# Indirect DMAs of GpSimd issued one by one instead of in bursts, in a two-layer cross-attention and mixture-of-experts kernel

**Trace summary.** One profiled execution on the slowest core, in us unless ns is written; L12 is line 12 of the kernel. 1 busy time (PEld: TensorE's weight loads), 2 busy tenths in 40 slices (PEclk: granted clock), 3 DMA queues, 4 the chain that ended last, 5 costly groups with the idle time before them and its releaser, 6 DMA issues.

```text
span 474.4 us, 10837 instructions
## 1 busy us (share of the span) xinstructions
PE 408.5 (86%) x3660; PEld 318.3 (67%) x3660; DVE 307.1 (65%) x881; ACT 259.6 (55%) x556; POOL 284.4 (60%) x538
## 2 busy tenths in 40 slices
PE   4868879999999967946997997789896999999996
PEld 3746556766677746735875786678684877887774
DVE  3655966888988844726632444276678695969664
ACT  1223455777777833514564587248667458374552
POOL 7795788777975355376287030737287644384552
PEclk9997987999999995976999899979999798999999
DMA  8900054000040003010533211102200000000000
GB/s 213 350 12 0 1 169 128 3 3 3 2 167 6 3 34 96 17 51 22 148 105 112 72 40 39 48 18 61 62 24 11 1 0 3 22 2 23 0 23 23
DMA packets 27229, 25.11 MB, mean 53 GB/s; under 512 B 2779, under 2 KB 24283, under 8 KB 26843
## 3 DMA queue, kind: packets, MB, share of 16 engines
q1 hardware_dynamic: 24840, 20.09, 13.6%
q0 software_dynamic: 2048, 4.20, 2.8%
q10 hardware_dynamic: 288, 0.14, 0.1%
HBM read 14.32 MB, written 10.09 MB: 51 GB/s over the span
## 4 chain that ended last, share of the span: by engine, by line
PE 60%; POOL 11%; DVE 9%; another core or an unknown queue 8%; issue 5%; ACT 3%; DMA 2%; POOLq 0%; SPq 0%; DVEq 0%; ACTq 0%
PE PS L2219 7%; PE PS L1960 4%; PE PS L2045 4%; PE PS L2206 4%; PE PS L2047 4%; PE PS L2046 4%; PE PS L1949 3%; PE PS L2099 3%; PE PS L2097 3%; PE PS L2098 3%; PE PS L1954 3%; PE PS L1994 3%; PE PS L1922 3%; PE PS L1937 2%
## 5 line engine op out<-in xcount | busy, mean ns | idle before, releaser
L931 POOL TENSOR_TENSOR HLO<-work,HHI 128x512 fp32r<-128x512 f32 x39 | 50.1, 1290 | 41.0 <-ACT HHI L1156 41.0
L1514 DVE TENSOR_TENSOR work<-PS,work 128x256 f32<-128x256 f32 x69 | 29.2, 423 | 47.3 <-ACT work L1112 33.6
L1112 ACT ACTIVATE work<-PS 128x256 f32<-128x256 f32 x69 | 26.4, 385 | 51.0 <-PE PS L2099 33.2
L2219 PE MATMUL PS<-W0D,work 128*128 (+1 forms) x276 | 46.3, 294 | 7.1 <-ACT work L1118 4.9
L876 POOL DMA_INDIRECT RAW<-YS,POS x32 | 30.7, 960 | 29.3 <-DMA YS<-YB 21.1
L1381 DVE TENSOR_REDUCE nmax<-PS 128x4 f32<-128x512 f32 x64 | 42.2, 683 | 9.4 <-PE PS L1922 9.2
L2219 PEld LDWEIGHTS PS<-W0D,work 128*128 128x128 f32 x276 | 39.6, 207 | 9.0 <-issue 8.1
L2206 PE MATMUL PS<-identf,work 128*128 128x128 f32 x138 | 28.9, 294 | 17.6 <-ACT work L1118 16.2
L988 ACT ACTIVATE EX<-PS 128x512 f32<-128x512 f32 x64 | 35.1, 604 | 13.1 <-PE PS L1937 12.9
L1163 ACT ACTIVATE work<-PS 128x512 f32<-128x512 f32 x40 | 23.9, 597 | 32.1 <-PE PS L2047 31.7
L2206 PEld LDWEIGHTS PS<-identf,work 128*128 128x128 f32 x138 | 18.8, 152 | 26.9 <-issue 17.8
(11 more groups left out here) (374 smaller groups left out, 1211.9 us busy)
## 6 DMA issues: line engine op xcount, KB each, us to landing
XB<-XS SPq DMA_DIRECT2D x11, 256.0 KB
YS<-YB SPq DMA_DIRECT2D x11, 256.0 KB
RAW<-in_first_gate_up_dram SPq DMA_DIRECT2D x1, 2304.0 KB, 12.5
XS<-XB SPq DMA_DIRECT2D x2, 960.0 KB, 5.4
W0D<-in_first_down_dram SPq DMA_DIRECT2D x1, 1152.0 KB, 14.8
X<-in_x_dram SPq DMA_DIRECT2D x4, 256.0 KB, 6.1
XS<-XB SPq DMA_DIRECT2D x1, 1024.0 KB, 6.9
out_dram<-X SPq DMA_DIRECT2D x3, 256.0 KB, 2.0
```

Of the source, the lines that this page charges most:

```text
L931: pool.tensor_tensor(HLO[k % LAG][:], HH[k % 2][:], HHI[k % LAG][:].bitcast(F32), ALU.subtract).then_inc(m_sem["lo"], 1)
L1514: dve.tensor_tensor(HMU[u % 3], PS[:, UNIT_BANKS[u % 3], F0:2 * F0], SGU[u % 2], ALU.mult).then_inc(u_sem["mul"], 1)
L2219: ins = pe.matmul(y, HTU[u % 2][:, c * P:(c + 1) * P], weights_of(u, W0D, 2 * D, c * D, D), start=(c == 0), stop=(c == 1))
```

**Starting point.**

| | before |
|---|---|
| timed runs | 438.3 us median (432.77 to 439.48, 3 runs) |
| profiled execution, first to last instruction | 474.4 us |
| TensorE busy | 408.5 us (86%), mean granted clock 0.930 |
| VectorE busy | 307.1 us (65%) |
| GpSimd busy | 284.4 us (60%) |
| ScalarE busy | 259.6 us (55%) |
| chain that ended last | TensorE 60%, GpSimd 11%, VectorE 9%, "another core or an unknown queue" 8%, issue 5% |
| indirect DMAs | 32 scatters (L859), 32 gathers (L876), 960 to 992 ns each |

**Computes.**

```python
x = x + tanh(g_xattn[0]) * L0_xattn(layernorm(x), ctx)       # strided attention
x = x + tanh(g_ffn[0])   * L0_ffn(layernorm(x))              # attention, then experts
x = x + tanh(g_xattn[1]) * L1_xattn(layernorm(x), ctx)       # attention both ways
x = x + tanh(g_ffn[1])   * L1_ffn(layernorm(x))              # 16 experts, all computed

# the experts of L0_ffn
logits = h2 @ router_w                                       # 8 experts
topw, topi = top_k(softmax(logits), 2)
topw = softmax(topw)
shared = swiglu(h2, sh_gate, sh_up, sh_down)
eout = einsum('etf,efd->etd', silu(gate) * up, e_down)       # gate, up: of each expert
spec = einsum('etd,te->td', eout, combine)                   # combine: topw at topi
return X + (shared + spec)
```

**Patch.** GpSimd's order is written anew. Before, the scatters and gathers stood in runs of up to thirteen or more with nothing between them. Now a half piece of weight splitting stands between any two of the first scatters, and behind those a new step `spaced`, which makes GpSimd wait until VectorE has finished a given unit (`u_sem["mul"]`, units counted from 1). The root for group 3's tokens (`scale:3`) moves ahead between the second and third scatter, and the last gathers move to later pauses. The order of the other engines is not changed, nor is any operation.

```diff
 POOL_ORDER = {
-    0: "scatter:0 scatter:0 scatter:0 scatter:0 scatter:0 scatter:0 scatter:0 scatter:0 high_weights:0 scale:3 low_weights:0 "
-       "high_weights:1 scatter:1 scatter:1 scatter:1 scatter:1 scatter:1 scatter:1 scatter:1 scatter:1 scatter:1 scatter:1 scatter:1 "
-       "scatter:1 scatter:1 scatter:1 scatter:1 scatter:1 low_weights:1 high_weights:2 low_weights:2 high_weights:3 low_weights:3 "
-       "high_weights:4 scatter:2 scatter:2 scatter:2 low_weights:4 high_weights:5 scatter:2 scatter:2 scatter:2 low_weights:5 "
-       "high_weights:6 scatter:2 low_weights:6 high_weights:7 scatter:2 low_weights:7 high_weights:8 low_weights:8 gather:0 gather:0 "
-       "gather:0 gather:0 gather:0 gather:0 gather:0 gather:0 root_before:0 bias:0 gather:1 gather:1 gather:1 gather:1 gather:1 gather:1 "
-       "gather:1 gather:1 gather:2 root_behind:0 gather:2 gather:2 root_before:1 low_matched:0 gather:2 bias:1 gather:2 gather:2 "
-       "gather:2 gather:2 gather:3 gather:3 gather:3 root_before:2 gather:3",
-    2: "gather:3",
-    3: "gather:3 gather:3 gather:3 root_behind:1",
+    0: "scatter:0 scatter:0 scale:3 scatter:0 high_weights:0 scatter:0 low_weights:0 scatter:0 high_weights:1 scatter:0 "
+       "low_weights:1 scatter:0 high_weights:2 scatter:0 low_weights:2 scatter:1 high_weights:3 scatter:1 low_weights:3 "
+       "scatter:1 high_weights:4 scatter:1 low_weights:4 scatter:1 high_weights:5 scatter:1 low_weights:5 scatter:1 "
+       "high_weights:6 scatter:1 low_weights:6 scatter:1 high_weights:7 scatter:1 low_weights:7 scatter:1 high_weights:8 "
+       "scatter:1 low_weights:8 scatter:1 spaced:0 scatter:1 spaced:1 scatter:1 spaced:2 scatter:1 spaced:3 scatter:2 spaced:4 "
+       "scatter:2 spaced:5 scatter:2 spaced:6 scatter:2 spaced:7 scatter:2 spaced:8 scatter:2 spaced:9 scatter:2 spaced:10 "
+       "scatter:2 spaced:11 gather:0 spaced:12 gather:0 spaced:13 gather:0 spaced:14 gather:0 spaced:15 gather:0 spaced:16 "
+       "gather:0 spaced:17 gather:0 spaced:18 gather:0 root_before:0 bias:0 spaced:19 gather:1 spaced:20 gather:1 spaced:21 "
+       "gather:1 spaced:22 gather:1 spaced:23 gather:1 spaced:24 gather:1 spaced:25 gather:1 root_behind:0 spaced:26 gather:1 "
+       "root_before:1 low_matched:0 bias:1 spaced:27 gather:2 spaced:28 gather:2 spaced:29 gather:2 spaced:30 gather:2 spaced:31 "
+       "gather:2 spaced:32 gather:2 spaced:33 gather:2 spaced:34 gather:2 root_before:2 gather:3 gather:3",
+    1: "gather:3",
+    2: "gather:3 gather:3",
+    3: "gather:3 root_behind:1",
+    4: "gather:3 gather:3",
     5: "bias:2",
...
+PACE = (20, 21, 22, 23, 24, 25, 26, 27, 28, 29, 30, 32, 33, 34, 35, 36, 37, 38, 39, 52, 53, 54, 55, 56, 57, 58, 58, 59, 60, 61, 62, 63, 64, 65, 66)
...
+            def spaced(i):
+
+                pool.wait_ge(u_sem["mul"], PACE[i])
+
...
-                "gather": gather, "root_before": root_before, "bias": bias, "root_behind": root_behind, "low_matched": low_matched})
+                "gather": gather, "spaced": spaced, "root_before": root_before, "bias": bias, "root_behind": root_behind, "low_matched": low_matched})
```

**Forecast.** The prediction took TensorE to bound the kernel over the units wherever nothing holds it. Added costs of plus 20 us and minus 9 for the bursts gave plus 11, hence 449 us, from 426 to 460.

**After the run.** Slower: a run takes 7.5% more time than it did.

| | before | after |
|---|---|---|
| timed runs, median | 438.2 us | 468.5 us (467.91 to 470.18, 4 runs) |
| ratio | | 1.075, 95% interval 1.068 to 1.081 |
| profiled execution, span | 474.4 us | 466.3 us (its own time 468.1) |

The change makes the kernel 30.3 us slower. The span of the profile fell at the same time, because the profiled execution of before was 36 us longer than the median of the timed ones, and that of after is not.

A forecast was written before the change was run, and what follows sets the result against it.

The forecast's parts named there:

- nine microseconds given back: TensorE's idle time during GpSimd's bursts of indirect DMAs, 25.5 us in the profile: a third counted as removed, minus 9 us.
- The scatters of set 0 and of set 1: GpSimd's first eight and next sixteen scatters: root chain and half pieces put between delay them, plus 5 and plus 8 us.
- Gathers of groups 1 and 2: GpSimd's paced gathers for these groups: they end right before VectorE reads them, plus 3 us.
- The last gathers: On the end's path: they go behind the second root (3.0 us) and another 1.28 us subtraction, plus 4 us.

**Why the prediction was too low.**

The prediction was 449 us, from 426 to 460, most likely slower; measured were 468.5. The direction was right, and the time lies outside the range. The main cause of the 30.3 us is that data come late: the new order puts other work of GpSimd in front of indirect DMAs that had little slack or none. With the new order of the scatters alone the kernel took 454.0 us against 436.2, with that of the gathers alone 451.2. Of the 19.5 us that the prediction was short, 9 are time that it took off for the bursts and 10 the gathers of groups 1 and 2; the scatters make up 4.8, and the last gathers cost 2.5 less than predicted. These add up to 21.3, as the parts, measured one by one, come to 2 us more than the whole.

**The step that failed first: nine microseconds given back.** The prediction let a third of TensorE's 25.5 us of idle time during the bursts, read from the profile of before, count in the timed runs. The second profile shows next to none of it: profiled again, the kernel before had a span of 437.6 us, and TensorE was busy for 15.96 of 18 and 30.22 of 32 us in the stretches of the scatters' bursts. The 474.4 us of the first profile against 438 timed was the sign, and the prediction saw it; it should have taken the sign at its full value.

**The scatters of set 0 and of set 1, plus 5 and plus 8 predicted, plus 17.8 measured** (15.3 without the longest of four times). These are the indirect DMAs that sort the tokens by expert; a block of a set is loaded back only when all of that set's have landed. The mechanism, scatters that end later because of the work put between them, was right, the size was not, and two terms were really one. GpSimd's last scatter of set 1 begins at 221.73 instead of 204.45 (first scatters at 167.02 and 166.76), 17.0 us later, because all nine pieces of weight splitting and three waits for units (2.09, 0.62 and 1.61 us) now stand before it; before, only three of the eighteen half pieces did. In the undisturbed kernel before, TensorE waits 0.92 us for the first block of set 1, on the chain that ended last, so that no slack takes up the delay there. Most of it reaches the end: with the scatters alone the first block of set 1 is 17.2 us late, and the kernel 17.8 us longer by the medians, though only 11.2 by the two profiled executions. The 9.74 us of waiting at set 0 is an early part of the same delay: with the new order of the scatters alone, but set 0's in a row again, the kernel still took 451.5 us, and the wait for set 1 grew from 3.90 to 12.59 us. None of the three waits for units is left there; the last scatter of set 1 then comes 13.3 us later than in the kernel before instead of 17, and the time stays. What stands in front of that scatter is read from GpSimd's timeline; no run put the weight splitting back alone. The prediction took slack off both terms (8 to 5 us, 9.9 to 8); it read them in an execution in which the units were late. While TensorE waited for set 0, its granted clock fell too; this window of the changed kernel stands against one with 11.63 us busy and a clock of 1.00 in the kernel before:

```profile
184.00:196.00 12.00, 2.26 (x12) 1.77 (x12) 4.55 (x9) 1.54 (x5) 10.57 (x13) 0.54 0.36 115
```

The mean of 0.54 means the lower level, 1.2 GHz, for most of the stretch. The four matmuls that turn the first block of set 1 took 1.09 us in the changed kernel and 0.63 in the kernel before.

**Gathers of groups 1 and 2, plus 3 predicted, plus 13.0 measured** (451.1 us with the whole order of the gathers and no waits for units in groups 1 and 2, against 438.1 with the last gathers moved alone). These are the indirect DMAs that bring the experts' results back to VectorE. Here the mechanism was wrong: the prediction let the new waits for units of work end just before VectorE reads, and taking these waits out in groups 1 and 2 changed nothing (451.1 against 451.2 us). What makes these gathers late is their place behind steps that need VectorE or ScalarE. The last gather of group 1 stands behind a root (of a normalisation) that VectorE releases just before it wants the gather; it then idles 5.54 us for it. All eight gathers of group 2 stand behind a bias addition that waits 1.39 us for ScalarE, where four stood ahead of it before; VectorE idles 5.53 us for the last of them. The order text shows both places without any profile. The 13.0 us also holds the waits for units at group 0's gathers, which that kernel kept; VectorE idles 0.89 us there. How much is due to either place was not measured.

**The last gathers, plus 4 predicted, plus 1.5 measured** (438.1 against 436.6 us, ratio 1.0053, interval 1.0018 to 1.0088). TensorE's wait there, 7.81 us, is longer than predicted, but VectorE's lag behind the kernel before, 7.2 us after it, shrinks to 0.9 within four chunks of the last stage, as the kernel before waits there too and then runs at a low clock. Part of the end's path was read as the end's price.

The measured terms, 17.8, 13.0 and 1.5, add up to 32.3 us (29.8 with 15.3 for the scatters); the whole change costs 30.3.

One reading helped throughout. An indirect DMA's row on GpSimd, 0.96 us, is not the time until its data are there. By the Trainium skill (Perfetto Trace Analysis, DMA Instruction — SWDGE (GPSIMD)) such a row ends when the descriptors are written, not when the data have moved. The trace agrees; the scatters of the changed kernel say of themselves:

```profile
DMA to landing us min/median/max: 2.2/2.3/3.7
```

**What to carry to other kernels.**

Compare the span of a profile with the timed runs before any wait in it is believed: a wait in an execution that is 8% too long may not be in the kernel, and it also hides how little slack there is elsewhere. For an engine with a fixed order, follow its whole queue up to the last DMA that a load waits for, and add up everything that moves in front of it; do not price each wait on the way by itself. The waits that spaced the gathers out cost nothing that could be measured (451.2 us with them, 451.1 without those of groups 1 and 2), but a step put ahead of a DMA brings along whatever that step waits for.

**What was not expected of the hardware.**

Long runs of indirect DMAs, one every 1.26 to 1.79 us, leave TensorE at work: in the second profile of the kernel before it was busy for 11.63 of the 12 us from 184 to 196, in which the first nine of the sixteen scatters of set 1 were issued without a break. The first profile has TensorE idle beside the same scatters, and no run shows why. And a wait of 7.81 us on TensorE, for a gather on the chain that ended last, cost 1.5 us, because the kernel without it loses nearly as much soon after: TensorE is busy for only 6.47 of 10 us there, and the next 8 us have a mean clock of 0.57.
